# Applying the second norm's affine step on TensorE, with VectorE's and ScalarE's steps reordered

### What does this kernel compute?

```python
h = h + h2
h = _batchnorm(h, bn2_g, bn2_b)      # per feature: (h - mu) / sqrt(var + 1e-5) * gamma + beta
...
x = x + _L0_gnn_ref(h, ...)          # the residual: called x2 in the kernel
h = jnp.maximum(_layernorm(x), 0.0)  # per node; relu
x = x + _L1_gnn_ref(h, src, dst, W_self, W_inter)
# in _L1_gnn_ref: h = feature * (out_deg ** (-0.5))[:, None]   (called g in the kernel)
```

### What was edited?

- ScalarE's affine pass over a group (`normed`, tile `zn`) is gone. TensorE multiplies the group's columns by a diagonal matrix of the scale (`scale_diag`, made once) and adds a second matmul, of the shift broadcast along its free axis with the identity, in the same PSUM bank. Four transposes become eight float32 matmuls.
- ScalarE takes a group's deviation (`norm_scale`) ahead of the rows (`scaled_rows`) of the group before it, where it took the rows first.
- VectorE's single step `residual` is cut in three (`residual`, `stats`, `mean_var`), and `constants` in two (`shift`, `weighted`). Their order in a turn is residual of the newest group, mean and variance of the group before, shift of the group three back, statistics of the newest, weighted constants of the group three back.
- Scale and shift stand in one tile (`norm2`), written by ScalarE and VectorE directly; a copy is gone, and two products with the degree become one.
- TensorE's loop over the groups is unrolled.

```diff
             def _(act):
-                def normed(s):
-                    w = s.width
...
-                    of = resident_cols(k, s) if s.kept else zT[:, s.slot, 0:w]
-                    act.activation(zn[:, s.slot, 0:w], of, ACT.Identity,
-                                   bias=tiles[4][:, :], scale=tiles[3][:, :]).then_inc(zn_ready, 1)
...
-                    act.activation(rstd[0:r, s.slot, 0:n], lnvar[0:r, s.slot, 0:n], ACT.Exp, scale=-0.5)\
-                        .then_inc(rstd_ready, 1)
+                    act.activation(norm_cols(k["norm2"], s, 0, 1), lnvar[0:r, s.slot, 0:n].unsqueeze(1), ACT.Exp,
+                                   scale=-0.5).then_inc(rstd_ready, 1)
...
-                walk(act, NG, RING, [(0, normed), (3, scaled_rows), (2, norm_scale)], NODE_SIZES, KEPT)
+                walk(act, NG, RING, [(2, norm_scale), (3, scaled_rows)], NODE_SIZES, KEPT)
             def _(dve):
+                dve.wait_ge(sems[4], 1)
+                dve.tensor_scalar(scale_diag[:, :], k["ident"][:, :], tiles[3][:, :], None, ALU.mult)\
+                    .then_inc(diag_ready, 1)
...
+                def stats(s):
+                    r, n = s.rows, s.tiles
                     dve.wait_ge(x2_ready, s.done)
...
-                        last = dve.bn_stats(stat[0:r, s.slot, j, :], to[:, j, :])
+                        last = dve.bn_stats(stat[0:r, s.slot, j, :], of[:, j, :])
                     last.then_inc(stats_ready, 1)
+
+                def mean_var(s):
+                    r, n = s.rows, s.tiles
                     dve.wait_ge(stats_ready, s.done)
...
-                def constants(s):
+                def shift(s):
                     dve.wait_ge(rstd_ready, s.done)
-                    dve.scalar_tensor_tensor(cols(k["shift2"], s, 4), mv[0:r, s.slot, 0:n, 0], -1.0,
-                                             rstd[0:r, s.slot, 0:n], ALU.mult, ALU.mult)\
+                    dve.scalar_tensor_tensor(norm_cols(k["norm2"], s, 1, 2), mv[0:r, s.slot, 0:n, 0].unsqueeze(1),
+                                             -1.0, norm_cols(k["norm2"], s, 0, 1), ALU.mult, ALU.mult)\
                         .then_inc(shift_ready, 1)
-                    dve.tensor_tensor(gscale[0:r, s.slot, 0:n], rstd[0:r, s.slot, 0:n], cols(out_deg, s, 4),
-                                      ALU.mult)
-                    dve.tensor_copy(cols(k["scale2"], s, 4), rstd[0:r, s.slot, 0:n])
+
+                def weighted(s):
                     dve.wait_ge(shift_ready, s.done)
-                    dve.tensor_tensor(gshift[0:r, s.slot, 0:n], cols(k["shift2"], s, 4), cols(out_deg, s, 4),
-                                      ALU.mult).then_inc(gshift_ready, 1)
-                walk(dve, NG, RING, [(2, constants), (0, residual)], NODE_SIZES, KEPT)
+                    if s.had(R):
+                        dve.wait_ge(g_ready, s.ago(R))
+                    dve.tensor_tensor(gnorm[0:r, s.slot, :, :], norm_cols(k["norm2"], s, 0, 2),
+                                      cols(out_deg, s, 4).unsqueeze(1).broadcast_to([r, 2, 4]), ALU.mult)\
+                        .then_inc(gshift_ready, 1)
+                walk(dve, NG, RING, [(0, residual), (1, mean_var), (3, shift), (0, stats), (3, weighted)],
+                     NODE_SIZES, KEPT)
             def _(pe):
...
-                    pe.wait_ge(zn_ready, s.done)
+                    if not s.kept:
+                        pe.wait_ge(z_landed[s.slot], s.moved())
                     if s.had(2):
                         pe.wait_ge(x2_ready, s.ago(2))
+                    of = resident_cols(k, s) if s.kept else zT[:, s.slot, 0:s.width]
                     for j in range(s.tiles):
-                        last = pe.transpose(banks[s.bank][0:r, j * D:(j + 1) * D],
-                                            zn[:, s.slot, j * r:(j + 1) * r], k["ident"][:, :])
+                        to = banks[s.bank][0:r, j * D:(j + 1) * D]
+                        pe.matmul(to, of[:, j * r:(j + 1) * r], scale_diag[:, :], start=True, stop=False)
+                        last = pe.matmul(to, tiles[4][:, 0:1].broadcast_to([P, r]), k["ident"][:, :], start=False,
+                                         stop=True)
                     last.then_inc(turned, 1)
-                walk(pe, NG, RING, [(0, turn)], NODE_SIZES)
+                walk(pe, NG, RING, [(0, turn)], NODE_SIZES, KEPT, unrolled=True)
```

More of the change, by code:

```diff
@@ L186, in cols, with norm_cols @@
     return t[:, bass.ds(s.index * width, width)]
+def norm_cols(t, s, first, last):
+    if s.tail:
+        return t[0:s.rows, s.index, first:last, :]
+    return t[:, bass.ds(s.index, 1), first:last, :].rearrange("p a c j -> p (a c) j")
 def group_rows(t, s):
@@ L277, in build @@
         k["out_deg"] = sb("out_deg", [P, NC])
-        k["scale2"] = sb("scale2", [P, NC])
-        k["shift2"] = sb("shift2", [P, NC])
+        k["norm2"] = sb("norm2", [P, NG + 1, 2, 4])
         k["resident"] = sb("resident", [P, KEPT, 512])
@@ L1478, in normed_stage @@
         zT = sb("zT", [P, R, 512])
-        zn = sb("zn", [P, R, 512])
+        scale_diag = sb("scale_diag", [P, P])
         x2 = sb("x2", [P, R, 4, D])
@@ L1484, in normed_stage @@
         lnvar = sb("lnvar", [P, R, 4])
-        rstd = sb("rstd", [P, R, 4])
-        gscale = sb("gscale", [P, R, 4])
-        gshift = sb("gshift", [P, R, 4])
+        gnorm = sb("gnorm", [P, R, 2, 4])
         x_landed = [sem(f"x_landed{i}") for i in range(R)]
@@ L1493, in normed_stage @@
         order_stored = sem("order_stored")
-        zn_ready, turned, x2_ready, stats_ready, mv_ready = (
-            sem("zn_ready"), sem("turned"), sem("x2_ready"), sem("stats_ready"), sem("mv_ready"))
+        diag_ready, turned, x2_ready, stats_ready, mv_ready = (
+            sem("diag_ready"), sem("turned"), sem("x2_ready"), sem("stats_ready"), sem("mv_ready"))
         act_held = sem("act_held")
@@ L1512, in load @@
                         if s.had(R):
-                            sp.wait_ge(zn_ready, free)
+                            sp.wait_ge(turned, free)
                         of = group_rows(k["zT"], s)
@@ L1547, in _ @@
                     act.activation(t[rs, cs], t[rs, cs], ACT.Exp, scale=-0.5).then_inc(deg_ready, 1)
-                act.wait_ge(sems[4], 1)
-                def normed(s):
-                    w = s.width
[L1552 to L1557, removed]
-                    of = resident_cols(k, s) if s.kept else zT[:, s.slot, 0:w]
-                    act.activation(zn[:, s.slot, 0:w], of, ACT.Identity,
-                                   bias=tiles[4][:, :], scale=tiles[3][:, :]).then_inc(zn_ready, 1)
                 def norm_scale(s):
@@ L1580, in scaled_rows @@
                         last = act.activation(g[0:r, s.slot, j, :], of[:, j, :], ACT.Relu,
-                                              bias=gshift[0:r, s.slot, j:j + 1],
-                                              scale=gscale[0:r, s.slot, j:j + 1])
+                                              bias=gnorm[0:r, s.slot, 1, j:j + 1],
+                                              scale=gnorm[0:r, s.slot, 0, j:j + 1])
                     last.then_inc(g_ready, 1)
-                walk(act, NG, RING, [(0, normed), (3, scaled_rows), (2, norm_scale)], NODE_SIZES, KEPT)
+                walk(act, NG, RING, [(2, norm_scale), (3, scaled_rows)], NODE_SIZES, KEPT)
             @block.vector
@@ L1611, in residual @@
                         dve.sem_inc(held, 1)
+                    of = resident_rows(k, s) if s.kept else x2[0:r, s.slot, 0:n, :]
                     for j in range(n):
-                        last = dve.bn_stats(stat[0:r, s.slot, j, :], to[:, j, :])
+                        last = dve.bn_stats(stat[0:r, s.slot, j, :], of[:, j, :])
                     last.then_inc(stats_ready, 1)
+                def mean_var(s):
+                    r, n = s.rows, s.tiles
                     dve.wait_ge(stats_ready, s.done)
@@ L1637, in _ @@
             @block.tensor
             def _(pe):
+                pe.wait_ge(diag_ready, 1)
                 def turn(s):
                     r = s.rows
-                    pe.wait_ge(zn_ready, s.done)
+                    if not s.kept:
+                        pe.wait_ge(z_landed[s.slot], s.moved())
                     if s.had(2):
                         pe.wait_ge(x2_ready, s.ago(2))
+                    of = resident_cols(k, s) if s.kept else zT[:, s.slot, 0:s.width]
                     for j in range(s.tiles):
-                        last = pe.transpose(banks[s.bank][0:r, j * D:(j + 1) * D],
-                                            zn[:, s.slot, j * r:(j + 1) * r], k["ident"][:, :])
+                        to = banks[s.bank][0:r, j * D:(j + 1) * D]
+                        pe.matmul(to, of[:, j * r:(j + 1) * r], scale_diag[:, :], start=True, stop=False)
+                        last = pe.matmul(to, tiles[4][:, 0:1].broadcast_to([P, r]), k["ident"][:, :], start=False,
```

(6 more changed lines are left out.)

### What does the profiler show before the change?

How to read it: one execution, slowest core, us unless ns; L and a number is a source line. 1 busy time by engine, 2 the same in 40 slices (tenths; PEclk the granted TensorE clock), 3 DMA queues, 4 the chain that set the end, 5 groups by cost and what they waited for, 6 DMA issues and landing times. The chain is left out here.

```text
span 3573.2 us, 65261 instructions
## 1 busy us (share of the span) xinstructions
PE 2430.9 (68%) x13325; PEld 1840.4 (52%) x13325; DVE 2487.9 (70%) x9840; ACT 1912.7 (54%) x5706; POOL 2381.8 (67%) x2165
## 2 busy tenths in 40 slices
PE   4566666666666666666665679995334777888898
PEld 3454455554454554454543544442222656777888
DVE  9666666666666766666676866667886445567998
ACT  0455555555555555555554534446996012456887
POOL 0577777777777777777774567775732777774343
PEclk9888888888888888888887989997555799899999
DMA  8344444444444444444446940354696223444576
GB/s 336 71 90 91 89 84 89 89 90 90 89 89 89 90 90 88 88 88 88 90 91 205 395 186 7 116 154 148 211 368 247 65 86 101 124 142 141 176 251 222
DMA packets 316341, 486.39 MB, mean 136 GB/s; under 512 B 61962, under 2 KB 138922, under 8 KB 312726
## 3 DMA queue, kind: packets, MB, share of 16 engines
q1 hardware_dynamic: 193364, 350.90, 29.0%
q0 software_dynamic: 106336, 106.13, 17.5%
q10 hardware_dynamic: 16354, 26.27, 2.0%
HBM read 278.83 MB, written 204.24 MB: 135 GB/s over the span
## 5 line engine op out<-in xcount | busy, mean ns | idle before, releaser
L694 POOL DMA_INDIRECT rows_in<-in_x_dram,ends x782 | 767.7, 982 | 345.4 <-issue 237.0
L700 POOL DMA_INDIRECT table<-group,target x391 | 632.7, 1618 | 158.5 <-issue 116.2
L1786 PE MATMUL bank<-e_g,e_hot 128*128 x2344 | 392.4, 319 | 127.0 <-DVE e_hot L1747 114.6
L1657 POOL DMA_INDIRECT order<-pair,order_at x391 | 374.5, 958 | 154.1 <-issue 130.4
L1727 POOL DMA_INDIRECT e_g<-g,e_order x391 | 375.2, 960 | 121.8 <-issue 107.9
L1786 PEld LDWEIGHTS bank<-e_g,e_hot 128*128 128x128 f32 x2344 | 336.6, 212 | 183.0 <-issue 165.9
L1747 DVE TENSOR_SCALAR e_hot<-e_wide,e_key,block_base 128x256 f32<-128x256 f32 x586 | 264.3, 452 | 238.9 <-PE bank L1786 96.5
L956 ACT ACTIVATE h<-rows_in,negmean 128x128 f32<-128x128 f32 (+1 forms) x782 | 249.8, 390 | 292.4 <-DVE negmean L747 291.9
L1080 PE MATMUL bank<-message,same 128*128 128x144 f32 (+1 forms) x782 | 186.8, 374 | 242.6 <-DVE message L812 123.4
L1063 PE MATMUL bank<-Wkv,hT 128*128 128x256 f32 (+1 forms) x782 | 295.2, 464 | 77.3 <-ACT hT L983 77.3
L1099 PE MATMUL bank<-base_high,ident_h 128*128 128x196 f16 x391 | 114.0, 292 | 321.3 <-DVE chosen L839 314.5
(11 more groups left out here) (231 smaller groups left out, 7172.5 us busy)
## 6 DMA issues: line engine op xcount, KB each, us to landing
table<-a_zeros SPq DMA_DIRECT2D x26, 1084.5 KB
b_acc<-table SPq DMA_DIRECT2D x97, 288.0 KB
attr<-in_edge_attr_dram SPq DMA_DIRECT2D x195, 128.0 KB
xn<-in_x_dram SPq DMA_DIRECT2D x97, 256.0 KB
h_nodes<-hn SPq DMA_DIRECT2D x97, 256.0 KB
b_h<-h_nodes SPq DMA_DIRECT2D x97, 256.0 KB
d_xg<-in_x_dram SPq DMA_DIRECT2D x97, 256.0 KB
g<-d_g SPq DMA_DIRECT2D x97, 256.0 KB, 4.0
```

Of the source, the lines that this page charges most:

```text
L694: pool.indirect_dma_start(rows_in[0:s.rows, s.slot, j, end, :], None, x, bass.IndirectOffsetOnAxis(ends[0:s.rows, 2 * s.index + j, end:end ...
L700: pool.indirect_dma_start(table, bass.IndirectOffsetOnAxis(target[0:s.rows, 2 * s.index + j:2 * s.index + j + 1], 0), group[0:s.rows, s.sl ...
L1657: pool.indirect_dma_start(k["order"], bass.IndirectOffsetOnAxis(k["order_at"][0:r, t:t + 1], 0), k["pair"][0:r, t, :], None).then_inc(stor ...
L1786: last = pe.matmul(spans[:, bass.ds(bank + 4 * c, 4), :].rearrange("p a n -> p (a n)"), hot[:, i % HR, c * P:(c + 1) * P], rows, start=Fal ...
```

### How fast was the old version?

| what | before |
|---|---|
| runs, us | 3570.21, 3574.16, 3574.67 |
| profiled execution, us | 3574.94 |
| span of its trace, us | 3573.2 |
| TensorE matmul, busy share of the span | 68% |
| VectorE | 70% |
| ScalarE | 54% |
| GpSimd | 67% |
| mean granted TensorE clock | 0.855 |

### What was predicted before the run?

ScalarE was taken to bound the stage, with full DMA queues in its streamed stretch. Gains of 25 us (resident) and 8 us (streamed), less some 4 us for a slow clock, sum to 29 us: 3545 us, between 3529 and 3562.

### Faster or slower?

The kernel now needs 1.2% more time.

The changed kernel takes 3615.76 us (median of 4 runs, 3609.39 to 3619.14) against 3573.17 us for the kernel before (4 runs, 3570.21 to 3574.67): ratio 1.0118, 95% interval 1.0101 to 1.0136. It is slower by about 43 us. The spans of the two profiled executions differ by 3607.7 - 3573.2 = 34.5 us, and that is what the traces can explain.

A forecast was written before the change was run, and what follows sets the result against it.

The forecast's parts named there:

- the queues are full already: Streamed groups: DMA queues already full at 360 GB/s, so only 0.15 us of 2.88 a group granted, 8 us gained.
- a slow clock at the stage's start: Start of the changed stage: some 4 us taken off the gain for a slow clock.
- 2.2 us instead of 2.79: Resident groups: three engines near 2 us plus some handover give 2.2 us a group, 25 us gained over 42.
- The sizes of the engines' work: Resident groups, without the affine pass: ScalarE needs about 2.0 us a group, VectorE 1.9.
- eight float32 products fit: TensorE, resident groups: eight float32 matmuls for four transposes take 1.8 us a group at full clock, 3.6 at 0.50.
- a TensorE at half clock wherever it waits for DMA: Streamed groups: 3.6 us instead of 2.88, 40 us more against 25 gained, about 3590 us; chance of slower 0.08.

### Why was the prediction wrong?

**What the main cause is.** The stage walks 42 groups whose input stays in SBUF (resident) and 56 whose input zT is read back from HBM (streamed); x is loaded and g stored for all of them. The changed order of VectorE's steps finishes a group's g about four groups after its residual instead of two. SyncE issues loads and stores in one order, waits there for g before it stores it, and so sends the next loads later: in the resident groups 3.2 us ahead of their use instead of 9.3, in the streamed ones 5.9 instead of 8.3. The streamed groups lost 42 us by that, 203 against 161, and the resident ones gained only 7. Three runs show it. With the changed kernel's store of g moved two groups further back in SyncE's order, and nothing else changed, the time was 3542.53 us instead of 3615.76 (kernel before in the two series: 3576.14 and 3573.17). With the kernel before and its stores one group earlier in that order, it was 3612.36 us, without any of the change. With VectorE's order alone put back in the changed kernel, it was 3571.35 us.

**The step that failed.** The prediction priced each engine's work and the queues' rate, and granted 0.15 us of gain to each of the 56 streamed groups since "the queues are full already". It took it for granted that the loads would leave as early as before. They did not: those groups lost 42 us (203 against 161) at 286 GB/s instead of 360. The rest of the sum came out once the loads left in time: with the store of g moved back the resident groups gained 24 us (93 for 117) and the streamed ones 9 (152 for 161), where the prediction had 25 and 8, and the time was 3542.53 us, near the 3545 forecast. The 4 us that it took off for a slow clock at the stage's start was not measured apart; TensorE's granted clock was 0.50 there for 6 us, from 2449 to 2455.

The trace of the kernel before had a sign of it. SyncE's queue already waited for g there, 78.5 us among the resident groups and 31.4 us among the streamed ones, so a later g had to make later loads. That wait alone was no cost: no engine waited for a load among the resident groups, and ScalarE only 3.1 us for zT among the streamed ones. What was left to lose was the lead of the loads, 9.3 and 8.3 us. The lag numbers in the diff showed the delay of g: VectorE's constants went from two groups back at the start of its turn to three groups back at its end.

**Why this bounds the time.** In the streamed groups a load of x for group i leaves about 1.1 us after the store of g of group i-6 (loads, residuals and stores numbered in order of time), so six groups share one circle: load to residual, residual to store, store to load. That was 8.3 + 7.5 + 1.1 = 16.9 us before, or 2.8 us a group, and 5.9 + 14.4 + 1.1 = 21.4 us after, or 3.6 us, as measured (2.84 and 3.58). Such a sum holds for any steady loop; it is a bound only when no part of it has slack. Before, zT lay there when it was wanted (3.1 us of waits for it); after, TensorE waited 72.8 us for zT.

The part without slack is shorter than this circle. After the change VectorE takes the weighted constants of a group at the end of the turn that began with the residual of the group three later. So the load of group i-3 has to be there before g of group i-6 can be stored and the load of group i can leave: three groups share this path. By the same count it was 5.9 us from load to residual, 3.6 from that residual to the store and 1.1 to the next load, 10.6 us, or 3.5 us a group. With four transposes in place of the products the first term was 5.2 us, and the period fell to 3.33 us. With the store two groups further back in SyncE's order five groups share the path, and the period was 2.76 us, with the queues full. In the kernel before the constants of a group stand behind the residual of the next group only, so five groups share the path; with its stores one group earlier it is four, and the period rose from 2.84 to 3.54 us.

**The resident groups.** The prediction had them at 2.2 us instead of 2.79, a gain of 25 us. They came to 2.62 us, 7 us gained. The sizes of the engines' work were right: VectorE was busy 77.45/42 = 1.84 us a group and ScalarE 79.28/42 = 1.89, where the prediction had 1.9 and about 2.0, and with the store moved back the groups took 2.21 us. What was left out is again the late load, for which VectorE waited 20.8 us in this stretch.

**TensorE.** That eight float32 products fit was right: with the store of g moved back, VectorE waited for TensorE among the resident groups only at the stage's start (3.4 us). What four transposes would have taken with the loads in time was not run. The rival that the prediction named, a TensorE at half clock wherever it waits for DMA, did not happen: the granted clock was 0.95 in the resident and 0.89 in the streamed stretch, where it had been 0.50 with transposes. That this rival had 3.6 us for a streamed group, and 3.63 was measured, is chance: the clock was not the cause. Behind late loads the products are a second part of the loss: with four transposes in their place (the affine step left out) the changed kernel took 3591.06 us, about 25 us less, though the clock there was 0.50.

**Where the wait stands.** In the streamed groups of the changed kernel SyncE's queue stood 76.6 us in front of the store of g, and sent no load in that time. The Trainium skill, on the page "DMA: Bandwidth & Descriptors", section "Anatomy of one DMA — SWDGE (gpsimd) path", says that DMA engines do not wait on semaphores: the wait happens on the issuing sequencer, before dispatch. The section is on DMAs that GpSimd issues; here the issuer is SyncE, and the trace agrees. The Trainium skill, in the section "Rules for kernel authors" of the same page, says to issue a DMA early and wait for it late. The change did the reverse to the loads, by way of a store: in the streamed groups they left 5.9 us ahead of their use instead of 8.3.

**What stays open.** VectorE's order was put back as a whole. How much of g's delay comes from the constants' lag of three instead of two, and how much from their place at the end of the turn, was not taken apart. Whether stores issued by another engine than SyncE would do as well as the later place was not tried.

### What carries over to other kernels?

When a change reorders a software pipeline, follow its last product to the queue that stores it, and see which loads stand behind that store in the same engine's order; a later product shortens the lead of every one of them. Where one engine issues both, the lag of the store has to hold the age of what it stores and the lead that the loads need, together. Here a load stood behind the store of six groups before it: of these six, the way from residual to store took 2.6 periods before the change and 4.0 after it in the streamed groups, which left the loads a lead of 2.9 and 1.7. A lag of seven groups instead of five for that one store took the ratio to the kernel before from 1.0118 to 0.9912. And read the queue's own waits before: a queue that waits for a product while its load buffers are free ties the loads to that product. Whether this costs time is told by the lead of the loads, and by whether an engine waits for them.

### What did the runs show of the hardware that was not expected?

- TensorE's granted clock went with its work: 0.50 in this stage with four transposes a group, in three kernels, and 0.89 to 1.00 with eight float32 products, in three others, also where TensorE waited for zT in 47 of 56 groups (0.89). Whether the kind of the work did it or its amount, no run here separates.
- Full queues were not one rate: 360 GB/s at a DMA share of 1.01 in the streamed groups before, 380 GB/s at 1.04 with the changed kernel's stores moved back. GpSimd's own transfers, which are part of both rates, overlapped that stretch for longer in the second (62.17 us of GpSimd's busy time in it against 41.13); whether they make the difference was not looked into.
